# First attention of a four-stage transformer kernel: its loop over eight turns of four head groups written out

**Profile.** How to read it: one execution, slowest core, us unless ns; L and a number is a source line. 1 busy time by engine, 2 the same in 40 slices (tenths; PEclk the granted TensorE clock), 3 DMA queues, 4 the chain that set the end, 5 groups by cost and what they waited for, 6 DMA issues and landing times. The chain is left out here.

```text
span 3627.8 us, 48598 instructions
## 1 busy us (share of the span) xinstructions
PE 3035.7 (84%) x13997; PEld 2361.5 (65%) x13997; DVE 2036.0 (56%) x4778; ACT 1803.3 (50%) x4816; POOL 1192.8 (33%) x3421
## 2 busy tenths in 40 slices
PE   6257776767677757777999998999999999999989
PEld 5146666666666656664444444888888888888864
DVE  6388888888888879868411112343443343343335
ACT  2499898989898969940201001223323223233221
POOL 2477676767676747710100000001001010010000
PEclk9555555555555555555999999999999999999989
DMA  4200000000000000002100000000000000000001
GB/s 146 72 24 19 19 18 19 18 19 18 19 18 19 18 19 18 1 33 89 32 0 0 0 0 23 30 12 17 29 12 17 12 17 29 0 29 12 1 16 47
DMA packets 33738, 85.01 MB, mean 23 GB/s; under 512 B 3829, under 2 KB 4089, under 8 KB 30961
## 3 DMA queue, kind: packets, MB, share of 16 engines
q1 hardware_dynamic: 33524, 83.02, 6.5%
HBM read 68.32 MB, written 14.68 MB: 23 GB/s over the span
## 5 line engine op out<-in xcount | busy, mean ns | idle before, releaser
L975 ACT ACTIVATE a_junk_act<-a_exps,a_thr 128x256 bf16<-128x256 f32 (+2 forms) x1536 | 922.9, 613 | 1.1 <-POOL a_thr L922 1.1
L726 PEld LDWEIGHTS a_ps_o<-v_all,a_pT 128*128 128x128 f32 x2560 | 573.3, 333 | 14.4 <-ACT x_all L996 7.6
L726 PE MATMUL a_ps_o<-v_all,a_pT 128*128 (+1 forms) x2560 | 561.4, 366 | 11.4 <-ACT a_pT L988 11.4
L685 PE MATMUL a_ps_s<-a_kT,a_qT 64*128 64x384 f32 (+3 forms) x512 | 146.0, 616 | 429.8 <-ACT a_exps L957 399.9
L1593 POOL TENSOR_TENSOR a_probs<-a_probs,a_rinv 128x1024 f32<-128x1024 f32 x64 | 121.5, 1899 | 1116.6 <-DVE a_rinv L1619 1116.6
L685 PEld LDWEIGHTS a_ps_s<-a_kT,a_qT 64*128 64x128 f32 x512 | 69.3, 296 | 488.1 <-ACT a_exps L957 440.9
L1416 PE MATMUL a_ps_p<-a_xT_high,a_w_low 128*128 128x512 f32 (+1 forms) x768 | 316.4, 412 | 6.9 <-DVE a_w_low L1604 6.9
L1532 ACT ACTIVATE a_probs<-a_probs 128x1024 f32<-128x1024 f32 x64 | 67.9, 1061 | 497.6 <-DVE a_probs L1612 497.6
L975 ACT ACTIVATION_READ_ACCUMULATOR a_junk_act<-a_exps,a_thr 128x1 f32 x1536 | 307.6, 200 | 0.0
L1645 DVE TENSOR_TENSOR x_all<-a_ps_y,x_all 128x512 f32<-128x512 f32 (+1 forms) x128 | 88.6, 692 | 378.3 <-PE a_ps_y L1498 378.3
L1419 PE MATMUL a_ps_p<-a_xT_high,a_w_high 128*128 128x512 f32 (+1 forms) x768 | 300.7, 392 | 0.0
(11 more groups left out here) (219 smaller groups left out, 6129.8 us busy)
## 6 DMA issues: line engine op xcount, KB each, us to landing
a_qT<-q_scratch SPq DMA_DIRECT2D x128, 128.0 KB
a_loaded<-in_w1T SPq DMA_DIRECT2D x8, 1536.0 KB, 6.3
a_kT<-k_scratch SPq DMA_DIRECT2D x128, 64.0 KB
a_loaded<-in_wo1T SPq DMA_DIRECT2D x8, 1024.0 KB, 4.8
xT_all<-in_qw_gu SPq DMA_DIRECT2D x4, 1376.0 KB, 5.8
p_xT<-in_xT SPq DMA_DIRECT2D x16, 256.0 KB, 6.2
q_scratch<-p_high SPq DMA_DIRECT2D x16, 256.0 KB
q_scratch<-p_low SPq DMA_DIRECT2D x16, 256.0 KB
```

Source lines behind the costliest of these rows:

```text
L685: nc.tensor.matmul(ps_s[:, j, col:col + L], qT[rows, s, j // 2, qt * P:(qt + 1) * P], kT[rows, s, 0:L], start=(col == 0), stop=False, skip ...
L726: last = nc.tensor.matmul(ps_o[:, col + j * HD0:col + (j + 1) * HD0], pT[:, bank, j * P:(j + 1) * P], v_all[:, i, kb, :], start=(x == 0 an ...
L975: last = nc.scalar.activation(junk_act[:, c, j, 0:L], exps[u][:, j, col:col + L], ACT.Sign, bias=thr[:, u, j:j + 1], scale=-1.0, accum_out ...
```

**Old kernel.**

| | us |
|---|---|
| time, median of 3 runs | 3630.75 (3629.9 to 3631.77) |
| the profiled execution, own time | 3629.64 |
| its span | 3627.8 |
| busy over the span: TensorE matmuls | 3035.7 |
| VectorE | 2036.0 |
| ScalarE | 1803.3 |
| GpSimd | 1192.8 |

**Task.**

```python
q = (hidden_states @ Wq.T)   # 4 sequences x 32 heads x 512 rows x 16
k, v = ...                   # 8 key/value heads, each shared by 4 query heads
qr, kr = apply_rope(q, cos, sin), apply_rope(k, cos, sin)
draft = einsum('bhqd,bhkd->bhqk', qr, kr) + causal
_, draft_indices = top_k(draft, 128)        # each row keeps its 128 largest scores
mask = 0 where draft_indices (and causal), else the lowest float
attn = softmax(qr @ kr / sqrt(16) + mask)
out = attn @ v
```

**Change tried.** The loop that all four compute engines share, and the loop of the DMA queue, are replaced by loops of the program that writes the instructions. The instructions of all eight turns stand one after another, with constants as wait values and addresses. Operations, their order on each engine, buffers and semaphores are the same.

```diff
             for u in range(-AHEAD, 0):
                 run(0, u, False)
-            with eng.Fori(0, TURNS - 1) as ii:
+            for ii in range(TURNS):
                 for u in range(UNITS):
-                    run(ii, u, False)
-            for u in range(UNITS):
-                run(TURNS - 1, u, True)
+                    run(ii, u, ii == TURNS - 1)
...
             load(0, 0)
             load(1, 1)
-            with sp.Fori(1, GROUPS // 2) as ii:
-                for s in range(2):
-
-                    sp.wait_ge(scored, ii * (4 * KINDS) + 2 * KINDS * (s - 1))
-                    load(ii * 2 + s, s)
+            for i in range(2, GROUPS):
+                sp.wait_ge(scored, 2 * KINDS * (i - 1))
+                load(i, i % 2)
```

**Effect.** Change in run time: -1.2%.

The kernel with the loops written out takes 3586.39 us (median of four runs, 3584.96 to 3589.58), against 3630.82 us for the kernel before (median of four, measured beside it). The ratio is 0.9879, with a 95% interval of 0.9862 to 0.9896, that is 38 to 50 us less. The profiled execution took 3589.58 us; its span is 3587.8 us, 40.0 us shorter than the span before.

The account below looks back on a forecast made before the run. The prediction took ScalarE to set the pace: 40.6 us of jump stops removed, 3 us taken off for longer waits, so 38 us less: 3630.8 - 38 = 3592.8, said as 3593 us, range 3582 to 3608 us.

Parts of the forecast that it names:

- the reading of two rows together: ScalarE, top of loop body: 12 stops before the exponentials are 6 jumps back times 2, 40.6 us, 6.8 us per jump.
- ScalarE sets the pace: First attention, 200 us from 790 us: ScalarE busy 184.97 us, VectorE 169.99, matmuls 146.05, GpSimd 143.88.
- The give-back of 3 us: ScalarE in the attention: without stops it waits a little oftener for transposes, so 3 us of the saving comes back.
- the ceiling: ScalarE's 12 issue stops between 190 and 1590 us: removing all six jumps saves at most 40.6 us.
- register arithmetic: Arithmetic on wait values disappears, but ScalarE's other instructions stand back to back, so it was counted as nothing.
- VectorE's issue stops: VectorE's selection, which the transposers wait on: its 27.5 us of issue stops would mostly vanish.
- The way to the other side: Straight code fetched anew: 1 us more in each of 84 loop units, minus 40.6 us, 3674 us; slower chance 0.06.

**Why the prediction was right.**

**The main cause.** Removing six jumps back on ScalarE is the whole effect. In the kernel before, ScalarE stood idle twice after each of its six jumps back to the top of its loop, 40.6 us in 12 stops; in the kernel after there is no such stop, and the kernel takes 44.4 us less (38 to 50 us by the interval). With ScalarE alone written out the kernel took 3585.64 us, as fast as with all engines written out (3586.39 us). With all engines but ScalarE written out it took 3630.91 us, as slow as before. That the stops are waits for code to be fetched is inferred, from what a shift of the loop and a longer body did; it is the account that fits all runs.

**The forecast** was 3593 us, in a range of 3582 to 3608 us, by removing 40.6 us of stops and taking 3 us off for waits that would grow. The step that held is the reading of two rows together: the total of the waits gave 12 stops, and the timeline placed two of them right behind the copy that ends a turn, so that 6 jumps times 2 made up the 12. That ScalarE sets the pace (184.97 us busy of 200) held too: GpSimd has jump stops of the same kind, 16.1 us in six, and they are still there (16.6 us) in the kernel with only ScalarE written out, which is as fast as the full change.

**The give-back of 3 us did not come.** The prediction called 40.6 us the ceiling and took 3 us off it for transposes that ScalarE would wait for oftener. ScalarE's waits for the transposes were 72.5 us over the whole attention before and 71.3 us after, 77 of them in both. These are short local handshakes within a unit, from ScalarE's copy to TensorE's next transposes; they did not live on slack that the stops had given the other engines. Each turn became shorter by 178.79 - 171.93 = 6.86 us, six times which is 41.2 us. The spans of the two profiled executions differ by 40.0 us, which is what the stops say. The medians differ by 44.4 us, because the profiled execution before lay 1.2 us under its median and the one after 3.2 us above. With ScalarE alone written out it was 45.9 us. So some 4 to 5 us by the medians go beyond the ceiling of 40.6 us. They are not explained. The interval of 38 to 50 us holds the ceiling, and register arithmetic, at no more than 0.6 us a turn, is a candidate that no run rules out.

**VectorE's issue stops were misread.** The prediction said that its 27.5 us of them, in 23 stops, would mostly vanish. They are 24.2 us in 20 stops after. All but one of the 20 last about 1.1 us, and they stand before the selection's first instruction, right behind the branch with which VectorE skips its rare repeated selection. That branch comes in each of the 96 units, in straight code as well; 20 of the 96 are followed by such a stop. The misreading cost nothing because VectorE does not set the pace, but the label "issue" alone doesn't say which jump it stands for; its line and its count do.

**The register arithmetic was counted as nothing, and it is small.** In a kernel with two turns in each pass, a turn that began without a jump but took its wait values and addresses from registers lasted 171.88 us, against 171.93 us with constants on all engines and 171.33 us with constants on ScalarE alone. Between nothing and 0.6 us a turn, it is no rival to the 6.7 us of a jump, but it is not shown to be nothing. A kernel in which each turn was a loop that runs once took 3589.27 us, but its register instructions had been folded into constants, so it shows only that loop instructions without a jump back are cheap.

**The way to the other side** was that straight code is fetched all the time while a loop body is kept near. The trace shows the reverse for the DMA queue that fetches ScalarE's instructions (q14) and those of at least one other engine: it moved 183 packets before, 160 with ScalarE alone written out and 131 with all written out. ScalarE's loop was not kept, so straight code fetches no more than the loop did, and ScalarE shows no stop for it. For the other queue (q8) the premise was true: 31 packets before, 61 after. That one serves TensorE: with two turns in each pass TensorE's jump back grew from 0.2 us to between 3.4 and 3.9 us, and the queue's packets to 67. The doubled fetching cost nothing measurable: with everything but ScalarE written out it was 61 packets, and the ratio to the kernel before 1.0 (0.999 to 1.0009).

**What the price of a jump is made of.** The branch itself takes 45 ns; the 6.7 us behind it are two stops, read here as two waits for code. With 16 instructions put ahead of ScalarE's prologue, which moves the unchanged loop by 16 places, the second wait of each jump disappeared: 6 stops and 16.7 us instead of 12 and 40.6, and the kernel took 3606.18 us, 25.3 us less. The account that this was forecast from is that the loop's first instructions had stood just before the edge of a block of fetched code, so that two blocks had to be waited for. The Trainium skill, in "Runtime: NRT & Kernel Launch", section "Instruction fetch mechanics", says that prefetch runs only forward and that a taken branch to a place outside the two blocks at hand must first have its target fetched by DMA. By that rule, each jump back in a body too long for two blocks has to wait, and ScalarE's trace agrees: 12 stops with jumps, none without. TensorE's jumps back in the same kernel, 0.2 us each, had no such wait.

**What to carry to other kernels.**

Look in the waits for stops put down to "issue", divide their count by the number of times the loop jumps back, and find one in the timeline: where they stand at the top of the body on the engine that sets the pace, their sum is about what writing out the loop on that one engine will return, here 40.6 us read and 45.9 measured with ScalarE alone written out. Stops under the same label whose count does not divide so, as VectorE's 23, stand for something else. The other engines could keep their loops here. If the code must stay a loop, two turns in a pass bring more than half of it (3602.96 us), though a longer body can make an engine stop that kept the shorter one, as TensorE did. A few idle instructions ahead of the loop can bring more than half as well (3606.18 us), if the loop's head happens to lie at the end of a block; the timeline shows that as a second stop a few instructions after the first.

**What was not expected of the hardware.**

Where a loop lies in memory changed the kernel's time by 25.3 us, 0.7%, though nothing in it changed: 16 increments of a spare semaphore ahead of ScalarE's prologue, and so ahead of its loop, took away the second of two stops at each jump back, about 3.7 us each. The stops themselves are long beside the branch: 3.1 us and 3.7 us after an instruction of 45 ns. And the engines differ. The packets that fetch instructions are about 8 KB on one queue (1.49 MB in 183) and 16 KB on the other (0.51 MB in 31); on the first, bodies of loops were fetched again in every turn; the second, TensorE's, moved nothing from 370 to 1480 us while the body was one turn, and 32 packets from 383 to 1260 us when it was two.

Left open: in the profiled execution of the kernel after, which was the slowest of its four, ScalarE's counting instructions last 621 ns on the mean against 613 before, and a turn takes 171.93 us. With ScalarE alone written out they last 613 ns and a turn takes 171.33 us. No run here says why.
